# Two of four scan inputs made by GpSimd, the other two with a PSUM bank each

**Trace summary.** The page is one execution under the profiler, slowest core; times in us unless marked ns, Lnnn a source line. Parts: engine busy times, 40 slices in busy tenths (PEclk is TensorE's granted clock), DMA queues, the critical chain, the costliest instruction groups (busy, mean ns, idle before and its releaser), DMA issues. The chain is left out here.

```text
span 1792.3 us, 29553 instructions
## 1 busy us (share of the span) xinstructions
PE 1534.5 (86%) x9125; PEld 1168.4 (65%) x9125; DVE 1373.1 (77%) x2044; ACT 1132.3 (63%) x2115; POOL 1043.0 (58%) x885
## 2 busy tenths in 40 slices
PE   5755856786868998999989999899998999999975
PEld 2324534663556767887678777787777877787764
DVE  5866866878777977879787797868878688786884
ACT  1417756666565866668675776757767576765661
POOL 2225788778876467546564566645656456654561
PEclk8887978797879999999999999999999999999998
DMA  6249333343336678888788886878868788787965
GB/s 213 72 127 320 117 113 116 127 132 114 126 123 173 143 164 195 196 185 205 160 198 192 206 194 164 195 180 205 194 164 207 175 189 198 180 189 164 229 136 106
DMA packets 263607, 304.07 MB, mean 170 GB/s; under 512 B 100747, under 2 KB 203628, under 8 KB 262476
## 3 DMA queue, kind: packets, MB, share of 16 engines
q1 hardware_dynamic: 203276, 213.26, 42.1%
q0 software_dynamic: 60176, 88.94, 25.0%
HBM read 203.36 MB, written 107.25 MB: 173 GB/s over the span
## 5 line engine op out<-in xcount | busy, mean ns | idle before, releaser
L590 POOL DMA_INDIRECT out_y<-y_rows,token_of x144 | 232.1, 1612 | 369.3 <-ACT y_rows L886 260.0
L1287 DVE SCALAR_TENSOR_TENSOR y<-p_h,bcT,y 128x512 f32<-128x512 f32 x512 | 356.2, 735 | 33.6 <-PE p_h L1626 33.0
L863 ACT ACTIVATE decay_sb<-delta,a_neg 128x512 f32<-128x512 f32 x416 | 296.1, 715 | 126.8 <-DVE h L1276 97.6
L1637 PE MATMUL p_u<-ident,u_area 128*128 128x128 f32 x1664 | 270.3, 290 | 100.7 <-DVE h L1276 61.9
L1276 DVE TENSOR_TENSOR_SCAN h<-decay_sb,h_kept,p_u 128x512 f32<-128x512 f32 x208 | 260.4, 1271 | 102.6 <-PE p_u L1637 71.7
L1626 PE MATMUL p_h<-ident,h 128*128 128x128 f32 x2048 | 311.0, 289 | 22.8 <-DVE y L1287 21.2
L1276 DVE TENSOR_TENSOR_SCAN h<-decay_sb,p_u 128x512 f32<-128x512 f32 x208 | 247.7, 1211 | 98.5 <-PE p_u L1637 65.3
L1665 PE MATMUL p_gu<-area 128*128 128x128 f32 x2304 | 315.7, 282 | 0.8 <-DMA area<-in_expert_w 0.8
L853 ACT ACTIVATE u_area<-du,bcT 128x384 f32<-128x384 f32 (+1 forms) x512 | 308.7, 630 | 0.3
L1637 PEld LDWEIGHTS p_u<-ident,u_area 128*128 128x128 f32 x1664 | 208.5, 149 | 151.3 <-DVE h L1276 65.2
L1626 PEld LDWEIGHTS p_h<-ident,h 128*128 128x128 f32 x2048 | 251.7, 149 | 72.0 <-issue 36.1
(11 more groups left out here) (192 smaller groups left out, 2021.0 us busy)
## 6 DMA issues: line engine op xcount, KB each, us to landing
area<-in_expert_w SPq DMA_DIRECT2D x288, 384.0 KB
row_ring<-slot_store SPq DMA_DIRECT2D x144, 256.0 KB, 5.1
b_row<-b_store SPq DMA_DIRECT2D x96, 256.0 KB, 5.1
x_row<-row_store SPq DMA_DIRECT2D x8, 580.0 KB, 6.9
slot_store<-spare_row SPq DMA_DIRECT2D x1, 4640.0 KB, 17.6
row_ring<-row_store SPq DMA_DIRECT2D x8, 580.0 KB, 4.6
w_col<-slot_store SPq DMA_DIRECT2D x288, 0.5 KB
odd_sum<-spare_row SPq DMA_DIRECT2D x1, 4224.0 KB, 37.0
```

Of the source, the lines that this page charges most:

```text
L590: pool.indirect_dma_start((io["out"], odd_sum)[j][:, :], bass.IndirectOffsetOnAxis(ap=token_of[:, k, j:j + 1].bitcast(U32), axis=0), y_row ...
L863: act.activation(to, delta[c % 2][:, g, :], ACT.Exp, scale=a_neg[:, s * G + g:s * G + g + 1])\
L1287: dve.scalar_tensor_tensor(out=tile, in0=p_h[t % 2][:, :], scalar=bcT[c % 2][:, t, NS + s:NS + s + 1], in1=tile, op0=ALU.mult, op1=ALU.add ...
L1637: mm = pe.transpose(p_u[g % 2][:, t * P:(t + 1) * P], u_slot(n, t)[:, g * P:(g + 1) * P], ident[:, :])
```

**Old kernel.**

| what | value |
|---|---|
| time, median of 3 (lowest to highest) | 1797.53 us (1790.5 to 1806.91) |
| profiled execution, its own time / its span | 1794.42 us / 1792.3 us |
| TensorE matmul (PE) busy | 1534.5 us (86%) |
| VectorE (DVE) busy | 1373.1 us (77%) |
| ScalarE (ACT) busy | 1132.3 us (63%) |
| GpSimd (POOL) busy | 1043.0 us (58%) |
| mean granted TensorE clock | 0.934 |
| bytes moved by DMA | 304.07 MB, mean 170 GB/s |

**Computes.**

```python
def step(h, inp):
    dt, bt, ct, xt = inp
    dA = jnp.exp(dt[:, :, None] * A[None])
    h = dA * h + dt[:, :, None] * bt[:, None, :] * xt[:, :, None]
    y = jnp.einsum('bds,bs->bd', h, ct) + D * xt
    return (h, y)
...
x = x + _L0_attn_ref(xn, ...) + _L0_ffn_ref(xn, ...)   # the second: 8 of 32 experts for each token, and a shared one
```

**Change tried.** From the third chunk on GpSimd makes u of the last two groups (`POOL_GROUPS = 2`) in two instructions for each step, and ScalarE's u tiles become 256 wide instead of 384. TensorE transposes two groups instead of three for each step; each of these two has a bank `p_u` of its own, and the transposes into a bank wait for the scan of the same group one step before. The decay of every group goes to SBUF, so the scans of the last two groups have both operands in SBUF. `du_last` lies in the part of `du` that is no longer used, and holds two groups. The order of the work in each engine's program, the places of the side work and the share of expert tiles of each step (`SHARE`) are changed as well; some of these orders also hold in the first two chunks and ahead of the first step.

```diff
+POOL_GROUPS = 2
...
-SHARE = (8, 7, 6, 8, 8, 8, 8, 8, 10, 6, 8, 5, 8, 8, 8, 8)
+SHARE = (8, 7, 6, 8, 8, 8, 7, 8, 11, 6, 8, 5, 8, 8, 8, 8)
...
-        narrow = (G - 1) * P
-        u_last = [u_flat[:, U_SLOTS * narrow + i * T:U_SLOTS * narrow + (i + 1) * T] for i in range(2)]
+        narrow = (G - POOL_GROUPS) * P
+        u_last = [u_flat[:, U_SLOTS * narrow + i * POOL_GROUPS * T:U_SLOTS * narrow + (i + 1) * POOL_GROUPS * T]
+                  .rearrange("p (g t) -> p g t", t=T) for i in range(2)]
...
+        du_last = du[:, :, narrow:DI].rearrange("p (g a) b -> p g a b", g=POOL_GROUPS)
...
         def groups_turned(c):
-            return G - 1 if c >= POOL_FIRST else G
+            return G - POOL_GROUPS if c >= POOL_FIRST else G
...
-            def make_u(n):
+            def make_u(n, j):
                 m = n - POOL_FIRST * NS
                 c = n // NS
-                if m < 2:
+                if m >= 2:
+                    pool.wait_ge(S["scan"], G * (n - 2) + G - POOL_GROUPS + j + 1)
+                elif j == 0:
                     pool.wait_ge(S["u"], turned_u(POOL_FIRST * NS))
-                else:
-                    pool.wait_ge(S["scan"], G * (n - 1))
-                pool.wait_ge(S_b_row[n % 2], 16 * (m // 2 + 1))
+                if j == 0:
+                    pool.wait_ge(S_b_row[n % 2], 16 * (m // 2 + 1))
                 if n % NS == 0:
                     pool.wait_ge(S["du"], du_parts(c))
-                pool.tensor_tensor(u_last[n % 2], du_last[:, :], b_row[:, n % 2, :], ALU.mult).then_inc(S["u_last"], 1)
+                pool.tensor_tensor(u_last[n % 2][:, j, :].rearrange("p (a b) -> p a b", a=2), du_last[:, j, :, :],
+                                   b_row[:, n % 2, :].rearrange("p (a b) -> p a b", a=2), ALU.mult)\
+                    .then_inc(S["u_last"], 1)
...
-                beside(table, c, s, 1)
                 if n >= 1 and (n - 1) // NS % 2 == 0:
                     keep_h(n - 1)
-                spread_some(n)
+                beside(table, c, s, 1)
+                if POOL_FIRST * NS <= n + 1 < ALL_STEPS:
+                    make_u(n + 1, 0)
                 if down_pair(n - 1, 1) is not None:
                     add_pair(down_pair(n - 1, 1))
                 if POOL_FIRST * NS <= n + 1 < ALL_STEPS:
-                    make_u(n + 1)
+                    make_u(n + 1, 1)
...
-                to = p_u[1][:, :] if g == G - 1 and c >= POOL_FIRST else decay_sb[:, g % 2, :]
-                act.activation(to, delta[c % 2][:, g, :], ACT.Exp, scale=a_neg[:, s * G + g:s * G + g + 1])\
-                   .then_inc(S["decay"], 1)
+                act.activation(decay_sb[:, g % 2, :], delta[c % 2][:, g, :], ACT.Exp,
+                               scale=a_neg[:, s * G + g:s * G + g + 1]).then_inc(S["decay"], 1)
...
             def delta_x_last(c):
-                wait(dve, S["u_last"], NS * (c - POOL_FIRST))
-                dve.tensor_tensor(du_last[:, :], delta[c % 2][:, 3, :], xs2[:, 3, :], ALU.mult).then_inc(S["du"], 1)
+                wait(dve, S["u_last"], POOL_GROUPS * NS * (c - POOL_FIRST))
+                if c == POOL_FIRST:
+                    dve.wait_ge(S["uT"], TT * NS * POOL_FIRST)
+                for j in range(POOL_GROUPS):
+                    dve.tensor_tensor(du_last[:, j, :, :], *(v[:, narrow // P + j, :].rearrange("p (a b) -> p a b", a=2)
+                                                             for v in (delta[c % 2], xs2)), ALU.mult).then_inc(S["du"], 1)
...
-                if g == G - 1 and c >= POOL_FIRST:
-                    dve.tensor_tensor_scan(h[n % 2][:, g, :], p_u[1][:, :], u_last[n % 2], initial, ALU.mult,
-                                           ALU.add).then_inc(S["scan"], 1)
-                else:
-                    dve.tensor_tensor_scan(h[n % 2][:, g, :], decay_sb[:, g % 2, :], p_u[g % 2][:, :], initial, ALU.mult,
-                                           ALU.add).then_inc(S["scan"], 1)
+                source = u_last[n % 2][:, last, :] if by_pool else p_u[g % 2][:, :]
+                dve.tensor_tensor_scan(h[n % 2][:, g, :], decay_sb[:, g % 2, :], source, initial, ALU.mult,
+                                       ALU.add).then_inc(S["scan"], 1)
...
                 scan(n, 0)
                 scan(n, 1)
+                if gu_pair(n - 1, 1) is not None:
+                    gated_up(gu_pair(n - 1, 1))
                 if n >= 1:
                     add_y(n - 1, 0)
+                beside(table, c, s, 1)
+                if n >= 1:
                     add_y(n - 1, 1)
-                beside(table, c, s, 1)
-                if gu_pair(n - 1, 1) is not None:
-                    gated_up(gu_pair(n - 1, 1))
                 scan(n, 2)
-                if gu_pair(n, 0) is not None:
-                    gated_up(gu_pair(n, 0))
                 beside(table, c, s, 2)
                 scan(n, 3)
                 if n >= 1:
                     add_y(n - 1, 2)
                     add_y(n - 1, 3)
+                if gu_pair(n, 0) is not None:
+                    gated_up(gu_pair(n, 0))
...
-                wait(pe, S["scan"], m - 1)
+                if n <= POOL_FIRST * NS:
+                    wait(pe, S["scan"], m - 1)
+                else:
+                    pe.wait_ge(S["scan"], G * (n - 1) + g + 1)
...
                 if down_pair(n - 1, 1) is not None:
                     down(down_pair(n - 1, 1))
+                if c < POOL_FIRST:
+                    turn_u(n, 2)
                 if first is not None:
                     gate_up(first, 0)
-                turn_u(n, 2)
-                if first is not None:
                     gate_up(first, 1)
```

More of the change, by code:

```diff
@@ L275, in build_program @@
             (2, 2): [("post", "yT3")], (3, 1): [("post", "out0")], (3, 3): [("post", "out1")],
[1 row of a table removed]
-            (5, 2): [("own", "sh_gate")], (5, 3): [("own", "sh_up")], (6, 1): [("pre", "xnT0")],
-            (6, 2): [("pre", "xnT1")], (6, 3): [("pre", "wT")], (7, 1): [("pre", "x0")], (7, 2): [("pre", "x1")],
-            (7, 3): [("pre", "x2")], (8, 1): [("pre", "x3")], (10, 3): [("pre", "bc")], (11, 1): [("pre", "bcT")],
[3 rows of a table removed]
[1 row of a table added]
+            (5, 3): [("own", "sh_gate")], (6, 1): [("own", "sh_up"), ("pre", "xnT0")], (6, 2): [("pre", "xnT1")],
+            (6, 3): [("pre", "wT")], (7, 1): [("pre", "x0")], (7, 2): [("pre", "x1")], (7, 3): [("pre", "x2")],
+            (8, 1): [("pre", "x3")], (10, 3): [("pre", "bc")], (11, 1): [("pre", "bcT")], (11, 3): [("pre", "dt0")],
+            (12, 1): [("pre", "dt1")], (12, 3): [("pre", "dt2")], (13, 2): [("pre", "dt3")],
+            (15, 1): [("pre", "duT0")], (15, 2): [("pre", "duT1")], (15, 4): [("pre", "duT2"), ("pre", "duT3")],
         }
@@ L339, in turned_u @@
         def turned_u(n):
-            return G * min(n, POOL_FIRST * NS) + (G - 1) * max(n - POOL_FIRST * NS, 0)
+            return G * min(n, POOL_FIRST * NS) + (G - POOL_GROUPS) * max(n - POOL_FIRST * NS, 0)
         def du_parts(c):
@@ L347, in du_turns @@
         def du_turns(c):
-            return du_parts(c - 1) + 2
+            return du_parts(c - 1) + (1 if c >= POOL_FIRST else 2)
         def groups_turned(c):
-            return G - 1 if c >= POOL_FIRST else G
+            return G - POOL_GROUPS if c >= POOL_FIRST else G
         def h_kept_before(n):
@@ L409, in keep_b @@
                 if c >= POOL_FIRST + 2:
-                    sp.wait_ge(S["u_last"], NS * (c - POOL_FIRST - 1))
+                    sp.wait_ge(S["u_last"], POOL_GROUPS * NS * (c - POOL_FIRST - 1))
                 sp.dma_start(b_store[c % 2, :, :], bc_sb[0:NS, :]).then_inc(S["b_kept"], 16)
@@ L417, in load_b @@
                     sp.wait_ge(S["b_kept"], 16 * (c - POOL_FIRST + 1))
-                wait(sp, S["u_last"], m - 1)
+                wait(sp, S["u_last"], POOL_GROUPS * (m - 1))
                 sp.dma_start(b_row[:, n % 2, :], b_store[c % 2, s:s + 1, :].broadcast_to([P, T]))\
@@ L451, in load_pair @@
                   .then_inc(S_no[k], 16)
-            keep_rows(0)
             load_x(4)
             load_x(5)
+            keep_rows(0)
             load_x_row(0)
@@ L546, in _ @@
             table = {
-                (3, 1): [("post", add_out(0))], (4, 2): [("post", add_out(1))], (8, 1): [("pre", gate_x(0))],
+                (3, 1): [("post", add_out(0))], (5, 1): [("post", add_out(1))], (8, 2): [("pre", gate_x(0))],
                 (9, 1): [("pre", gate_x(1))], (9, 2): [("pre", gate_x(2)), ("pre", gate_x(3))],
                 (12, 2): [("pre", softplus_rest(0))], (13, 1): [("pre", softplus_rest(1))],
-                (13, 2): [("pre", softplus_rest(2))], (14, 1): [("pre", softplus_rest(3))],
+                (13, 2): [("pre", softplus_rest(2)), ("pre", softplus_rest(3))],
             }
@@ L660, in _ @@
                 if POOL_FIRST * NS <= n + 1 < ALL_STEPS:
-                    make_u(n + 1)
+                    make_u(n + 1, 1)
```

(87 more changed lines are left out.)

12 lines of the change are left out of this document (3 added, 9 removed), and 5 rows, old and new, of the table SIDE.

**Outcome.** New time over old: 1.0225, so slower.

| | median us (runs) | ratio to before, 95% interval |
|---|---|---|
| before, timed beside it | 1795.19 (4) | |
| after | 1833.07 (4) | 1.0225 [1.0188, 1.0263] |

The change makes the kernel about 38 us slower. The profiled execution after took 1824.53 us, its span is 1822.7 us and the mean granted TensorE clock 0.914 (before: 0.934).

What follows compares the result with a forecast made beforehand. The prediction took TensorE to bound the kernel from the third chunk on: 1797 - 108 (transposes) + 34 (clock) + 20 (slower scans) = 1743 us, 8 times in 10 between 1695 and 1800.

Steps and rivals of the forecast that it cites:

- the scans that read SBUF alone: VectorE, two scans of each step: 20% longer beside GpSimd's multiplications, 0.5 us a step, partly hidden; 20 us off the gain.
- the transposes taken out: TensorE, from the third chunk on: four of twelve input transposes fewer a step, 4 x 281 ns = 1.12 us, 108 us over 96 steps.
- all of it on the engine that sets the end: From the third chunk on: TensorE bounds the kernel, so the 108 us taken off it all lie on the bounding engine.
- the clock's share: TensorE's granted clock, 0.95 and not 0.98 when less busy: 0.35 us more a step, about 34 us over 96 steps.
- Waits for transposed input: VectorE's waits for transposes, 46.4 us before one group of scans in 800 us: separate banks let transposes run earlier against these.
- The slower case: GpSimd hands over the second input late in most steps: 0.5 us waiting each, no gain, 1845 us; slower by over 1%: 0.09.

**Why the prediction was wrong.**

The prediction was 1743 us, a gain of 3%; the kernel became 2.25% slower, 1833.07 against 1795.19 us. It became slower because scans that read both operands from SBUF are held while GpSimd works: that costs about 32 us. The forecast missed by 90 us, though, and most of that is a gain that did not come. The medians of three runs part the change:

| part of the change | forecast, us | measured, us |
|---|---|---|
| all changed orders alone | not named | +6.7 (1795.62 to 1802.35) |
| a second group made by GpSimd, 384 transposes fewer, decays in PSUM | -108 + 34 | -1.5 (to 1800.87) |
| decays in SBUF, transposes that wait for their own bank alone | +20 | +32.2 (to 1833.07) |

The ratios to before give 0.26, 0.05 and 1.94% for the three: the middle part is zero within the noise.

**The main cause of the slowdown, and a term that was mis-sized: the scans that read SBUF alone.** The forecast saw the exchange: it said that two scans of each step would now have both operands in SBUF beside GpSimd's multiplications. It priced this at 20%, 0.5 us a step, from the averages of another instruction (the convolution, 858 ns early and 1029 ns later), and hid more than half of it in VectorE's idle time. Measured, these scans took 0.92 us a step more (88 us in 96 steps): their median stayed at 1218 and 1276 ns, but single ones were held behind GpSimd's instructions for up to 6.0 us. The convolution's average had hidden the same shape: in the kernel before, its 96 instructions took 720 ns at least, 752 in the median and 2791 at most. With the decay of these scans put back into PSUM, and all else of the change kept but the waits of the separate banks, the scans returned to 1216 and 1274 ns and the time to 1800.87 us; with decay in SBUF and GpSimd's multiplications cut to 16 of 512 columns it was 1793.86 us. So the blocking costs 32 to 39 us; the second figure also holds GpSimd's lighter load. It is paid on both engines: with the decay in PSUM, VectorE's busy time was 85 us shorter and GpSimd's 58 us. Moving the decay of one group to SBUF in the kernel before costs 0.57% by itself. That the second group costs more than the first, since it meets a VectorE with less idle time left (163 instead of 211 us of 1000 from 700 to 1700 us), was argued and not tested.

**A second term mis-sized: the transposes taken out.** The forecast said four times 281 ns, 1.12 us a step and 108 us in all. That was the duration of an instruction that overlaps with the next. In the timeline of before a set of four moves the start of the next work by 0.43 us, so 41 us are all that could come back.

**The step that failed: "all of it on the engine that sets the end".** TensorE was busy 95% of the time, and the forecast took that as the bound. This, with the size of the transposes, is the largest part of the miss: 74 us of gain were counted on, after the clock's share, and at equal orders 1.5 us came. With 288 of the 384 transposes left out of the kernel before and nothing else changed, the time fell by 0.50% (0.29 to 0.71%), about 9 us of the 31 us taken off; the rest went into waiting and a lower clock, in shares that no run separates. In a step TensorE, ScalarE and VectorE wait for each other in turn, and VectorE's waits show how this shifted: from 700 to 1700 us, in before (first), with the changed orders alone (second) and after (third), in total, times, longest:

```profile
DVE h L1276 <- PE p_u L1637: 100.2, 78, 4.5
...
DVE h L1276 <- POOL h_kept L626: 20.5, 3, 7.5
...
DVE h L1276 <- ACT decay_sb L863: 13.7, 8, 4.8
```

```profile
DVE h L1273 <- PE p_u L1635: 59.6, 37, 3.1
DVE h L1273 <- ACT decay_sb L862: 39.6, 26, 6.7
...
DVE h L1273 <- POOL h_kept L625: 25.7, 3, 9.3
```

```profile
DVE h L1280 <- ACT decay_sb L869: 38.9, 25, 5.0
DVE h L1280 <- POOL h_kept L631: 32.8, 3, 11.4
...
DVE h L1280 <- PE p_u L1645: 23.4, 14, 3.1
```

Waits for transposed input fell from 100.2 to 23.4 us, as the forecast said, but the separate banks are not shown as the reason. The changed orders alone brought them to 59.6 us, and with the second group on GpSimd and the banks still shared they were 33.4 us. The orders also brought the 25 us more of waits for ScalarE's decay. The waits for the copy of the last state, at three starts of a chunk, grew from 20.5 to 32.8 us. With GpSimd's multiplications cut to 16 columns they were still 31.0 us, so the length of these is not the reason, and it stays open. What does go with the blocking is ScalarE: its waits for a scan to give back a decay buffer rose from 35 us (24.5 and 10.8) to 70.8 us in this stretch, and were 30 us (17.1 and 13.1) with the decay back in PSUM.

**The slower case was named for another reason.** The forecast's rival was that GpSimd hands over the second input late in most steps. VectorE waited for those inputs only twice, 9.8 us in all. The changed orders, which the forecast left out, cost 0.26% by themselves (0.03 to 0.50%). That is the sum of a gain and a loss: with them alone the first scan of the third chunk started at 501.25 instead of 514.50 us, and from there to the end the kernel took about 20 us longer (a gain of 13 us became a loss of 6.7 us). This loss lies in the same stage as the blocking.

**What to carry to other kernels.**

Before an operand is moved from PSUM to SBUF, ask whether its instruction on VectorE then has two SBUF inputs while GpSimd works beside it; if so, look at the least, median and greatest duration of instructions of that kind in the trace at hand, since an average of 20% more may be a few that are held for several times their length. Price work taken off TensorE by the distance between the starts of successive instructions, not by their durations. And test what an engine that is busy 95% of the time is worth by leaving some of its work out: here about three tenths of it came back. Last, an edit that also changes the order of work is best read stage by stage: here a lead of 13 us before the third chunk hid a loss of 20 us behind it.

**What the runs showed of the hardware that was not expected.**

A held scan can be passed by more than one GpSimd instruction. In the trace of the change one scan took 4.87 us while two GpSimd instructions of about 1.86 us went by, and another of the line took 6.03 us against a median of 1218 ns, with one GpSimd multiplication of the scan's inputs and two further ones of 512 columns beside it. GpSimd is held in its turn: its additions to `delta` took 1825 ns on average from 800 to 1600 us in the change, and 1288 ns with the decay of the scans put back into PSUM. Nor is it only the multiplication of the scan's inputs that holds a scan: with it cut to 16 of 512 columns, the scans that read SBUF alone took 1317 and 1379 ns on average, and the 19 of 192 that were still held (over 1.4 us) each met another GpSimd instruction with two inputs of 512 columns; the scans from PSUM took 1209 and 1269 ns on average in the same trace.
